# State-space stage without loops, gate logits as columns of its last product, both experts chosen for all rows at once in the dispatch

## The chip, the cores and the metric

One core of one Trainium2 chip runs the whole kernel in one launch. The metric is the device time of one execution in microseconds (us). The engines are TensorE (PE; its weight loads are PEld), VectorE (DVE), ScalarE (ACT), GpSimd (POOL) and SyncE (SP), which only issues transfers here.

## The reference

```python
h = _L0_tok_ref(x, ...)                        # attention over 16 frames per position, merges them to 8
h = h + _L0_attn_ref(_layernorm(h), ...)       # state-space block (Mamba): two norms, W_in, conv, scan, gate, RMS norm, W_out, + its input
h = h + _L0_ffn_ref(_layernorm(h), ...)        # 8 experts, each row takes the best 2 by the logits x @ w_gate
h = h + _L1_attn_ref(_layernorm(h), ...)       # linear attention with decay
h = h + _L1_ffn_ref(_layernorm(h), ...)        # 3 experts, each sequence of 32 rows takes the best 1

# of _L0_ffn_ref:
router_logits = x @ w_gate                     # w_gate: 192 x 8
top_p, top_i = top_k(softmax(router_logits), 2); top_p = top_p / sum(top_p)
```

There are 2048 rows of 192 columns, so 16 tiles of 128 rows.

## The kernel before

The kernel runs in stages, and a barrier of all engines stands between them: merging the frames (`merge_frames`), the projections and the convolution (`project_in`), the state space (`state_space`), the dispatch of row and expert pairs (`pair_dispatch`) and the first experts (`experts`), the linear attention, a second dispatch and the second experts. In each stage every engine has its own program. The order within a program is written as a list of pairs of a lag and a step: `pipelined` (L101) counts a number t up, and at each t it issues, in the order of the list, each step for the tile t - lag. A step waits for semaphores that other engines raise; an engine works through its program strictly in order, so whatever stands behind a wait waits too. With `straight=True` the program is written out; without it the middle part is a loop of two tiles.

In `merge_frames` DVE computes mean and variance of each row (`sum_rows`, `moments`, L600 to L607). POOL's `roots` (L651, lag 4) takes two roots in five operations: L656 and L657 add constants, L659 takes the power, L661 and L662 make the shift and the factor. ACT's list begins with `norm` (L525, lag 5), which needs the shift, and goes on with `add_normed`, `take_u`, `exponent`, `take_probs` and `take_h` (L520). TensorE's `steps` (L486, lag 7) multiplies the row normed twice with the 6 columns of `w_dt`, and DVE's `take_dt` (L614) adds a bias.

In `state_space` SP copies each tile of `xbc` to `xbc_tile` (L850), TensorE makes the decay sums and turns the tile (`decay_and_bc`, L867), ACT takes exponents and squares, POOL spreads `dt_a`, sums squares and takes two roots (L1042, L1047), and DVE carries the rest: `mask_bc`, `times_dt`, `mixing`, `add_skip`, `gate`, `mean_square`, `residual`, `sum_rows`, `moments`, `norm` (L957 to L1007). After `norm`, TensorE turns the row again (`turn`, L900), multiplies with `w_gate` (`route`, L907), and DVE finds the best two of 8 logits tile by tile in five instructions (L1009 to L1029). ACT also makes the high parts of the expert weights for the first five experts (`high_weights`, L941).

The dispatch (L1155) is a chain of small DVE operations; `then` (L1158) makes each wait for the one before. At the start of `experts` DVE makes the low parts of the expert weights (`low_weights`, L1474), four experts ahead of the first rows and four behind them (L1484, L1478); the first product (`up`, L1420) waits for all eight. POOL gathers the rows of each tile by an indirect transfer (L1380).

Of the kernel before, what the change touches and what calls it, by code (L numbers as in the profile page):

```python
# [145 lines left out]
def build(nc, dram):  # L146

    with ExitStack() as ctx:
# [16 lines left out]
        with ExitStack() as late:  # L165
            w = ExpertMemory(nc, late)
            with ExitStack() as first:
                w.hold_first(nc, first)
# [42 lines left out]
class Memory:  # L211


    def __init__(self, nc, ctx, sb):
# [10 lines left out]
        self.top = sb("top", [P, TILES * 2])  # L225
        self.pick = sb("pick", [P, TILES * 2])
        self.w_out = sb("w_out", [P, 3, D])
# [3 lines left out]
        self.w_qkv = sb("w_qkv", [HD + 1, 2, QKV])  # L231
        self.w_fc_high_ready = ctx.enter_context(nc.semaphore("w_fc_high_ready"))
# [50 lines left out]
class ExpertMemory:  # L283
# [13 lines left out]

    def hold_first(self, nc, ctx):
        self.low_ready = ctx.enter_context(nc.semaphore("w_fc_low_ready"))
# [37 lines left out]
def merge_frames(nc, dram, m, s, banks):  # L337
# [4 lines left out]
    with ExitStack() as ctx:  # L342
# [32 lines left out]
        w_dt = sb("w_dt", [HD, 2, NH])  # L375
# [7 lines left out]
        ps_dt = banks[7][:, 0:NH]  # L383
# [13 lines left out]
        ut_ev, ut_kept, ut_low, dt_out, w_high = (sem(n) for n in ("ut_out", "ut_high_ready", "ut_low_ready", "dt_out", "w_in_high_ready"))  # L397
# [3 lines left out]
        with nc.Block() as block:  # L401
# [16 lines left out]
            def _(pe):  # L418
# [36 lines left out]
                def bias_row(t):  # L455

                    if t.i == 0:
                        pe.wait_ge(m.w_in_loaded, 16)
                        for ch in range(2):
                            last = nc.tensor.matmul(ps_dtb, p["ln_b"][0:HD, ch:ch + 1].to_broadcast([HD, P]), w_in[:, ch, NIN - NH:NIN], start=ch == 0, stop=ch == 1)  # L460
# [15 lines left out]
                def turn_u(t):  # L476
# [3 lines left out]
                    if t.i == 0:  # L480
                        pe.wait_ge(dt_ready, 3)
# [4 lines left out]
                def steps(t):  # L486
# [3 lines left out]
                    need(pe, dt_out, t.i)  # L490
# [7 lines left out]
            def _(act):  # L498
                act.dma_start(m.param[:, :], dram["param"]).then_inc(params, 16)
                act.dma_start(w_in, dram["w_in"].rearrange("(c p) n -> p c n", p=HD)).then_inc(m.w_in_loaded, 16)  # L500
                act.dma_start(m.w_out[:, :, :], dram["w_out"].rearrange("(c p) n -> p c n", p=P)).then_inc(m.w_out_loaded, 16)
# [37 lines left out]

                def w_in_high(t):  # L540
# [11 lines left out]
                pipelined(act, TILES, [(5, norm), (5, add_normed), (6, take_u), (1, exponent), (2, take_probs), (3, take_h), (2, w_in_high), (4, row_high_part)], 8, straight=True)  # L552

            @block.vector
            def _(dve):
# [58 lines left out]
                def take_dt(t):  # L614
                    dve.wait_ge(dt_mm, t.i + 1)
                    nc.vector.tensor_tensor(m.dt[:, t.i * NH:(t.i + 1) * NH], ps_dt, dt_b[:, :], ALU.add).then_inc(dt_out, 1)

                def w_in_low(t):
                    if t.i == 0:
                        dve.wait_ge(m.w_in_loaded, 16)  # L620
                        for ch in range(2):
                            nc.vector.tensor_scalar(w_dt[:, ch, :], w_in[:, ch, NIN - NH:NIN], p["ln_w"][0:HD, ch:ch + 1], None, ALU.mult).then_inc(dt_ready, 1)
# [5 lines left out]
                def row_low_part(t):  # L628
                    if t.i == 0:
                        dve.wait_ge(dtb_mm, 1)  # L630
                        nc.vector.tensor_tensor(dt_b[:, :], ps_dtb, p["dt_bias"], ALU.add).then_inc(dt_ready, 1)
                    if t.i < 2:
# [1284 lines left out]
```

## Time and profile before

| | us |
|---|---|
| median of 3 runs | 626.74 |
| lowest, highest | 621.67, 632.22 |
| profiled execution | 626.9 |
| its span, first to last instruction | 624.8 |

| engine | busy us | share of the span |
|---|---|---|
| PE | 513.0 | 82% |
| PEld | 449.4 | 72% |
| DVE | 359.9 | 58% |
| ACT | 242.1 | 39% |
| POOL | 220.5 | 35% |

The shares are means over stages that have different limits. The table by stage, in the section on the rows, gives each stage's busy times; timelines list instructions in order of time, with the idle time ahead of them and what ended it in square brackets.

### The profile page before, as it was taken

How to read it: one execution, taken by the hardware profiler on the slowest of the kernel's cores; microseconds unless marked ns; L12 is line 12 of the kernel's file. 1: busy time of each engine (PE TensorE's matmuls, PEld its weight loads, DVE VectorE, ACT ScalarE, POOL GpSimd, SP SyncE). 2: the span in 40 equal slices, each digit the busy share in tenths (PEclk: the TensorE clock that was granted, in tenths of full speed). 3: DMA queues.
4: the chain of work that ended last, by engine and by line, in shares of the span. 5: the costliest groups of instructions: out<-in, count | busy, mean ns of one | idle time of the engine just before them, and what ended most of it. 6: DMA issues, size and time to landing. Idle time of an engine off the chain costs nothing. (4 is left out here: it accounts for less than half of the span.)

```text
span 624.8 us, 11806 instructions
## 1 busy us (share of the span) xinstructions
PE 513.0 (82%) x3467; PEld 449.4 (72%) x3467; DVE 359.9 (58%) x1116; ACT 242.1 (39%) x579; POOL 220.5 (35%) x332
## 2 busy tenths in 40 slices
PE   4999699949989612999999999996487852999995
PEld 3677578838878502899999999995376742899894
DVE  2566458778979796444545445453556643445543
ACT  1478756654755250222222222222435541232230
POOL 1245500016966420212122121202867313566641
PEclk9999879968989655999999999999679995999999
DMA  9993000014231260131131311111325321122210
GB/s 261 246 204 57 2 1 1 0 42 127 84 107 51 70 278 7 38 98 39 49 92 45 96 39 51 39 33 39 101 65 177 96 78 44 46 65 64 64 52 19
DMA packets 39766, 47.84 MB, mean 77 GB/s; under 512 B 5633, under 2 KB 33618, under 8 KB 39586
## 3 DMA queue, kind: packets, MB, share of 16 engines
q1 hardware_dynamic: 32754, 33.48, 19.1%
q0 software_dynamic: 6000, 12.30, 7.5%
q10 hardware_dynamic: 960, 1.38, 0.8%
q8 instruction: 31, 0.51, 0.4%
q14 instruction: 21, 0.17, 0.1%
HBM read 31.56 MB, written 10.32 MB: 67 GB/s over the span
## 5 line engine op out<-in xcount | busy, mean ns | idle before, releaser
L1469 ACT ACTIVATE hidden_room<-psum 128x768 f32<-128x768 f32 x57 | 46.2, 811 | 206.7 <-PE psum L1429 190.5
L1380 POOL DMA_INDIRECT rows_in<-x,token x57 | 56.0, 983 | 175.4 <-PE psum L1407 155.0
L1513 DVE TENSOR_TENSOR rows_turned<-psum,rows_turned 128x128 fp32r<-128x128 f32 x57 | 16.7, 292 | 121.9 <-ACT rows_turned L1462 92.2
L1451 PE MATMUL psum<-w_proj,hidden_room 128*128 x468 | 82.6, 326 | 1.1 <-DVE hidden_room L1504 1.1
L1451 PEld LDWEIGHTS psum<-w_proj,hidden_room 128*128 128x128 f32 x468 | 75.1, 190 | 1.4 <-issue 1.3
L1429 PE MATMUL psum<-w_fc_high,rows_turned 128*128 x234 | 64.1, 356 | 8.3 <-DVE w_fc_low L1476 8.0
L1504 DVE COPY hidden_room<-psum 128x512 f32<-128x512 f32 x114 | 58.3, 552 | 4.1 <-PE psum L1438 1.4
L1429 PEld LDWEIGHTS psum<-w_fc_high,rows_turned 128*128 128x128 f32 x234 | 39.2, 192 | 12.6 <-issue 8.9
L705 PE MATMUL psum<-w_fc_high 97*128 (+3 forms) x192 | 47.2, 409 | 0.6 <-PEq L401 0.6
L1438 PE MATMUL psum<-const,hidden_room 128*128 128x128 f32 x342 | 46.8, 273 | 1.1 <-ACT hidden_room L1469 1.1
L788 DVE SCALAR_TENSOR_TENSOR conv_out<-psum,param,conv_out 128x496 f32<-128x496 f32 (+2 forms) x60 | 41.6, 715 | 8.0 <-ACT conv_out L727 6.6
L705 PEld LDWEIGHTS psum<-w_fc_high 97*128 97x128 f32 (+1 forms) x192 | 37.9, 198 | 9.6 <-issue 0.7
L1438 PEld LDWEIGHTS psum<-const,hidden_room 128*128 128x128 f32 x342 | 40.8, 141 | 3.0 <-ACT hidden_room L1469 1.8
L1650 POOL DMA_INDIRECT expert_rows<-y,slot x32 | 32.4, 1011 | 29.3 <-POOLq L185 21.3
L1429 PE MATMUL psum<-w_fc_low,rows_turned 128*128 x156 | 40.7, 343 | 0.0
L1451 PE MATMUL psum<-w,hidden_room 128*128 x216 | 38.5, 328 | 1.7 <-DVE hidden_room L1504 1.7
L1451 PEld LDWEIGHTS psum<-w,hidden_room 128*128 128x128 f32 x216 | 34.6, 190 | 2.7 <-issue 2.4
L1039 POOL TENSOR_TENSOR dt_a_upto<-const,dt_a 128x192 f32<-128x192 f32 x16 | 9.9, 621 | 69.3 <-POOLq L692 59.6
L1429 PE MATMUL psum<-w_high,rows_turned 128*128 x108 | 30.4, 364 | 2.3 <-DVE rows_turned L1514 1.9
L1429 PEld LDWEIGHTS psum<-w_fc_low,rows_turned 128*128 128x128 f32 x156 | 27.3, 193 | 1.5
L1406 PE MATMUL psum<-const,rows_in 128*128 128x128 f32 x57 | 16.0, 281 | 13.8 <-DVE rows_in L1508 13.8
L1462 ACT ACTIVATE rows_turned<-psum 128x256 fp32r<-128x256 f32 x57 | 21.5, 378 | 15.1 <-PE psum L1407 15.1
(279 smaller groups left out, 1103.9 us busy)
## 6 DMA issues: line engine op xcount, KB each, us to landing
xbc_tile<-xbc SPq DMA_DIRECT2D x16, 320.0 KB, 2.8
w_proj<-in_w_proj SPq DMA_DIRECT2D x1, 4608.0 KB, 14.4
y<-rows_out SPq DMA_DIRECT2D x39, 96.0 KB, 1.6
sz<-in_x SPq DMA_DIRECT2D x16, 192.0 KB, 7.3
w_fc_low<-in_w_fc SPq DMA_DIRECT2D x2, 1536.0 KB, 32.3
w_fc_low<-in_w_fc SPq DMA_DIRECT2D x1, 2304.0 KB, 19.4
w<-in_w SPq DMA_DIRECT2D x3, 576.0 KB
x<-xf_tile SPq DMA_DIRECT2D x16, 96.0 KB, 1.6
```

The costliest lines, as they stand in the source:

```text
L705: last = nc.tensor.matmul(bank_of[kind][c][:, :], s.w_parts[0:k, w, half, ch * P:(ch + 1) * P], s.ut_parts[0:k, u, half, bass.ds(j * SB, SB)],
L788: nc.vector.scalar_tensor_tensor(full[:, :, back_by:], src[:, :, :BLK - back_by], p["conv_w"][:, 4 * c + 3 - back_by:4 * c + 4 - back_by], ...
L1380: nc.gpsimd.indirect_dma_start(out=x[:, t.odd, 0:D], out_offset=None, in_=src, in_offset=bass.IndirectOffsetOnAxis(ap=tile_token[:, t.i:t. ...
L1406: nc.tensor.transpose(ps_x[:, 0, :], x[:, t.odd, 0:P], c["ident"])
L1429: last = nc.tensor.matmul(ps_h[t.odd][:, at:at + width], xt[0:k, t.odd, x_part, :], w_up[w_part][0:k, bass.ds((e * 2 + block_of) * HID + a ...
L1438: last = nc.tensor.transpose(ps_t[ch // 4][:, (ch % 4) * P:(ch % 4 + 1) * P], hid[:, t.odd, ch * P:(ch + 1) * P], c["ident"])
L1451: last = nc.tensor.matmul(ps_y, ht[:, t.odd, ch, :], w_down[:, bass.ds((e * HC + ch) * D, D)], start=ch == 0, stop=ch == HC - 1)
L1462: act.activation(xt[:, t.odd, FIRST:STACK + 1, :], ps_x, ACT.Identity).then_inc(x_out, 1)
L1469: act.activation(hid[:, t.odd, :], ps_h[t.odd], gelu).then_inc(act_done, 1)
L1504: nc.vector.tensor_copy(ht[:, t.odd, chunks, :], ps_t[n]).then_inc(t_out, 1)
L1513: nc.vector.tensor_tensor(xt[:, t.odd, REST, :], ps_x[:, 0, :], xt[:, t.odd, FIRST, :], ALU.subtract).then_inc(x_low, 1)
L1650: nc.gpsimd.indirect_dma_start(out=y[:, t.i % AHEAD, k, :], out_offset=None, in_=dram["y1"], in_offset=bass.IndirectOffsetOnAxis(ap=m.slot ...
```

## The change

Four places change. In `merge_frames` the gate weights, with their column mean taken off, are set beside `w_dt` as 8 more columns, so that `steps` also gives the logits of the row normed twice; POOL makes the ratio of the residual's row to that one (`ratio`), and ACT scales the logits by it into 8 columns behind the row in `m.h` (`take_logits`). In `state_space` `w_out` gets 8 more columns, `w_out` times the centred gate weights, so that `project_out` and `residual` carry the logits along; `turn`, `route` and the five instructions per tile go. The stage is written out in full, the tile of `xbc` is read in place, three places in PSUM are doubled, the two roots are taken by one POOL operation two tiles apart, and DVE makes the low parts of the weights of the first five experts. In the dispatch DVE finds the best two of 8 logits for all 16 tiles at once. In `experts` three experts' low parts are left, one ahead of the rows of the first tile and two behind them.

```diff
 # merge_frames, TensorE
-                    need(pe, dt_out, t.i)
+                    need(pe, logits_out, t.i)
                     for ch in range(2):
                         last = nc.tensor.matmul(ps_dt, ut[:, t.odd, ch, :], w_dt[:, ch, :], start=ch == 0, stop=ch == 1)
...
 # merge_frames, ACT
+                def take_logits(t):
+                    act.wait_ge(dt_out, t.i + 1)
+                    act.wait_ge(ratio_set, t.i + 1)
+                    act.activation(m.h[:, t.i, D:], ps_dt[:, NH:], ACT.Identity, scale=ratio[:, t.odd:t.odd + 1]).then_inc(logits_out, 1)
...
-                pipelined(act, TILES, [(5, norm), (5, add_normed), (6, take_u), (1, exponent), (2, take_probs), (3, take_h), (2, w_in_high), (4, row_high_part)], 8, straight=True)
+                pipelined(act, TILES, [(5, norm), (5, add_normed), (6, take_u), (1, exponent), (2, take_probs), (3, take_h), (2, w_in_high), (4, row_high_part), (7, take_logits)], 8, straight=True)
...
 # merge_frames, POOL, at the end of roots(t)
                     nc.gpsimd.tensor_scalar(more[:, t.odd:t.odd + 1], root[:, t.odd, 0:1], 1.0, None, ALU.add).then_inc(shift_set, 1)
+                    pool.wait_ge(shift_set, 2 * (t.i + 1))
+                    need(pool, logits_out, t.i - 1)
+                    nc.gpsimd.tensor_scalar(ratio[:, t.odd:t.odd + 1], root[:, t.odd, 1:2], ve[:, t.odd, 1:2], more[:, t.odd:t.odd + 1], ALU.mult, ALU.mult).then_inc(ratio_set, 1)
...
 # state_space, SP
-                pipelined(sp, TILES, [(8, store), (0, copy_tile)], 12)
+                pipelined(sp, TILES, [(9, store)], 10, straight=True)
 # state_space, TensorE
-                pipelined(pe, TILES, [(6, add_squares), (3, mix_time), (9, turn), (10, route), (5, project_out), (1, decay_and_bc)], 12)
+                pipelined(pe, TILES, [(6, add_squares), (3, mix_time), (5, project_out), (1, gate_through_w_out), (1, decay_and_bc)], 7, straight=True)
 # state_space, ACT
-                pipelined(act, TILES, [(2, decays), (5, squares), (9, take_turned), (3, skips), (3, high_weights)], 12, straight=True)
+                pipelined(act, TILES + MS_TO_VAR, [(2, decays), (6, with_eps), (5, squares), (3, skips), (3, high_weights)], 7, straight=True)
 # state_space, DVE
+                    nc.vector.tensor_copy(m.rstd2[:, t.i:t.i + 1], rms[:, (t.i + MS_TO_VAR) % 4, 1:2])
...
+                def low_weights(t):
+                    e = t.i - 6
+                    if 0 <= e < E1_EARLY:
+                        of_one = slice(e * 2 * HID, (e + 1) * 2 * HID)
+                        dve.wait_ge(m.w_fc_high_ready, e + 1)
+                        nc.vector.tensor_tensor(m.w_fc_low[:, of_one], m.w_fc[:, of_one], m.w_fc_high[:, of_one], ALU.subtract).then_inc(m.w_fc_low_ready, 1)
...
-                pipelined(dve, TILES, [(2, mask_bc), (7, residual), (11, take_logits), (2, times_dt), (6, mean_square), (11, best), (7, sum_rows), (2, mixing),
-                                       (11, best_index), (11, keep_top), (7, moments), (4, add_skip), (11, keep_index), (8, norm), (4, gate)], 12)
+                pipelined(dve, TILES, [(2, mask_bc), (7, residual), (2, times_dt), (6, mean_square), (7, sum_rows), (2, mixing), (7, moments), (4, add_skip), (4, gate),
+                                       (2, scale_w_out), (9, norm), (3, low_weights)], 10, straight=True)
 # state_space, POOL
-                pipelined(pool, TILES, [(0, spread), (5, sum_squares), (6, root_of_mean_square), (7, root_of_variance)], 12)
+                pipelined(pool, TILES + MS_TO_VAR, [(0, spread), (5, sum_squares), (6, roots)], 7, straight=True)
...
 # pair_dispatch, DVE
-        nc.vector.tensor_tensor(one_hot[:, :, :], m.pick[:, :].unsqueeze(1).to_broadcast([P, E1, cols]),
-                                c["iota"][:, 0:E1].unsqueeze(2).to_broadcast([P, E1, cols]), ALU.is_equal)
-        top = m.top[:, :].rearrange("p (i k) -> p i k", k=2)
-        then(nc.vector.tensor_tensor(m.gate[:, :, 1], top[:, :, 1], top[:, :, 0], ALU.subtract))
+        nc.vector.tensor_scalar(from_end[:, :], c["iota"][:, 0:E1], float(E1), None, ALU.subtract)
+        of_pair = one_hot[:, :, :].rearrange("p e (i k) -> p k i e", k=2)
+        for k in range(2):
+            among = rest[:, :, :] if k else logits
+            then(nc.vector.reduce_max(high[:, k, :], among, AX_X))
+            then(nc.vector.tensor_tensor(hot[:, :, :], among, high[:, k, :].unsqueeze(2).to_broadcast(wide), ALU.is_equal))
+            then(nc.vector.tensor_tensor(hot[:, :, :], hot[:, :, :], from_end[:, :].unsqueeze(1).to_broadcast(wide), ALU.mult))
+            then(nc.vector.tensor_reduce(pick[:, k, :], hot[:, :, :], AX_X, ALU.min))
+            then(nc.vector.tensor_tensor(of_pair[:, k, :, :], pick[:, k, :].unsqueeze(2).to_broadcast(wide), from_end[:, :].unsqueeze(1).to_broadcast(wide), ALU.is_equal))
+            if k == 0:
+                then(nc.vector.scalar_tensor_tensor(rest[:, :, :], of_pair[:, 0, :, :], -3e38, logits, ALU.mult, ALU.add))
...
+        then(nc.vector.tensor_tensor(high[:, 1, :], high[:, 1, :], high[:, 0, :], ALU.subtract))
+        nc.vector.tensor_tensor(m.gate[:, :, 1], high[:, 1, :], m.rstd2[:, :], ALU.mult).then_inc(gate_set, 1)
...
 # experts, DVE
-                for e in range(n_exp // 2, n_exp):
+                for e in range(E1_EARLY + 1, n_exp):
                     low_weights(e)
...
-            for e in range(n_exp // 2):
-                low_weights(e)
+            low_weights(E1_EARLY)
```

## Rows read from the trace of the kernel before

**Rows 1.** Table by stage: length, busy time (instructions) by engine, PEclk, DMA share, GB/s

```profile
0.00:81.20 81.20, 65.97 (x637) 49.55 (x637) 41.13 (x192) 47.43 (x137) 28.12 (x87) 0.94 0.65 148
135.00:216.70 81.70, 70.52 (x528) 61.56 (x528) 68.56 (x259) 41.10 (x103) 53.64 (x97) 0.86 0.29 85
216.70:230.60 13.90, 1.81 (x34) 1.40 (x34) 12.57 (x32) 9.63 (x17) 1.33 (x3) 0.50 0.85 341
```

**Rows 2.** Timeline of ACT in the frames: start, us, engine, line, operation

```profile
38.34 0.55 ACT L528 ACTIVATE normed_twice<-h,minus_mean_times_roots,roots 128x192 f32<-128x192 f32 x1
...
61.73 0.55 ACT L528 ACTIVATE normed_twice<-h,minus_mean_times_roots,roots 128x192 f32<-128x192 f32 x1 [0.35 <-POOL one_more L662]
...
65.01 0.55 ACT L528 ACTIVATE normed_twice<-h,minus_mean_times_roots,roots 128x192 f32<-128x192 f32 x1 [0.39 <-POOL one_more L662]
...
67.06 0.41 ACT L523 ACTIVATE h<-psum,h_bias 128x192 f32<-128x192 f32 x1
...
75.44 0.55 ACT L528 ACTIVATE normed_twice<-h,minus_mean_times_roots,roots 128x192 f32<-128x192 f32 x1 [0.25 <-POOL one_more L662]
```

**Rows 3.** Timeline of POOL in the frames, first and last operation of one tile

```profile
63.10 0.21 POOL L656 TENSOR_SCALAR var_eps<-bn_mean_var 128x1 f32<-128x1 f32 x1 [1.40 <-DVE bn_mean_var L607]
...
64.76 0.22 POOL L662 TENSOR_SCALAR one_more<-roots 128x1 f32<-128x1 f32 x1
```

**Rows 4.** Table by stretch, columns as in rows 1: frames, drain, state space, attention

```profile
50.00:60.00 10.00, 10.00 (x127) 7.94 (x123) 6.64 (x34) 8.13 (x26) 4.94 (x16) 1.00 0.18 25
...
66.00:72.20 6.20, 4.28 (x34) 3.02 (x33) 3.17 (x17) 5.08 (x17) 3.55 (x12) 1.00 0.00 1
72.20:81.20 9.00, 4.85 (x22) 4.57 (x22) 2.58 (x11) 4.34 (x12) 2.74 (x8) 0.50 0.00 0
464.00:508.00 44.00, 35.10 (x252) 31.43 (x251) 27.51 (x116) 25.34 (x87) 21.79 (x26) 1.00 0.41 120
...
182.00:188.00 6.00, 6.00 (x31) 5.64 (x27) 3.42 (x14) 2.00 (x6) 2.23 (x5) 0.50 0.27 82
```

**Rows 5.** DVE timeline of the state space; last row: idle TensorE ahead of L874

```profile
156.79 0.28 DVE L959 TENSOR_TENSOR bc_masked<-psum,const 128x128 f32<-128x128 f32 x1
...
160.26 0.28 DVE L959 TENSOR_TENSOR bc_masked<-psum,const 128x128 f32<-128x128 f32 x1
...
171.77 0.29 DVE L959 TENSOR_TENSOR bc_masked<-psum,const 128x128 f32<-128x128 f32 x1
...
175.78 0.28 DVE L959 TENSOR_TENSOR bc_masked<-psum,const 128x128 f32<-128x128 f32 x1
...
211.16 0.38 DVE L1007 TENSOR_SCALAR xf_tile<-h,bn_mean_var,columns 128x192 f32<-128x192 f32 x1
...
215.10 0.17 DVE L1029 CAST pick<-top_index 128x2 f32<-128x2 uint32 x1
...
  DMA xbc_tile<-xbc: 8.6, 9
```

**Rows 6.** Timelines of DVE and of TensorE behind the dispatch

```profile
230.59 6.76 DVE L1476 TENSOR_TENSOR w_fc_low<-w_fc_low,w_fc_high 128x1536 fp32r<-128x1536 f32 x4
...
246.25 0.58 PE L1429 MATMUL psum<-w_fc_high,rows_turned 128*128 x1 [8.05 <-DVE w_fc_low L1476]
```

**Rows 7.** One line's instructions, the copy of three columns: min/median/max ns

```profile
L1771 ACT ACTIVATE h<-psum x16: 163/164/166, 451.2 to 507.3; 128x3 f32<-128x3 f32 x16
```

**Rows 8.** One line's instructions: the products with w_out, min/median/max ns

```profile
L893 PE MATMUL psum<-w_out,y_gated x96: 326/326/667, 147.8 to 206.7; 128*128 128x192 f32 x96
```

**Rows 9.** Timeline of DVE in the dispatch

```profile
216.73 0.43 DVE L1163 TENSOR_TENSOR one_hot_pairs<-pick,const 128x256 bf16<-128x256 f32 x1 [1.46 <-PEq L164]
...
217.28 0.69 DVE L1167 TENSOR_TENSOR_SCAN running_pairs<-one_hot_pairs 128x256 f32<-128x256 bf16 x1
...
219.54 0.42 DVE L1180 TENSOR_TENSOR places_pairs<-running_pairs,bases_pairs 128x256 f32<-128x256 f32 x1
```

**Rows 10.** One line's instructions: root of the mean square, min/median/max ns

```profile
L1045 POOL TENSOR_TENSOR columns<-columns,const x16: 543/578/1272, 152.6 to 207.7; 128x1 f32<-128x1 f32 x16
```

More of the change, by code:

```diff
@@ L224, in __init__ @@
         self.dt_a = sb("dt_a", [P, TILES * NH])
-        self.top = sb("top", [P, TILES * 2])
-        self.pick = sb("pick", [P, TILES * 2])
-        self.w_out = sb("w_out", [P, 3, D])
+        self.rstd2 = sb("rstd2", [P, TILES])
+        self.w_out = sb("w_out", [P, 3, D + E1])
         self.w_gate = sb("w_gate", [HD, 2, E1])
@@ L374, in merge_frames @@
         shift = sb("minus_mean_times_roots", [P, 2, 2])
-        w_dt = sb("w_dt", [HD, 2, NH])
+        w_dt = sb("w_dt_and_gate", [HD, 2, NH + E1])
+        ratio = sb("residual_to_normed", [P, 2])
         dt_b = sb("dt_bias_all", [P, NH])
@@ L817, in state_space @@
         sqs = sb("y_squares_summed", [P, 2, 2, P])
-        col = sb("columns", [P, 2, 8])
+        under = sb("under_roots", [P, 2, 2])
+        rms = sb("root_mean_square", [P, 4, 2])
         st = sb("bn_sums2", [P, 2, 6])
-        mv = sb("bn_mean_var2", [P, 2, 2])
+        mv = sb("bn_mean_var2", [P, 4, 2])
         xf = sb("xf_tile", [P, 2, D])
-        xft = sb("xf_turned", [HD, 2, 2, P])
-        lg = sb("logits", [P, 2, E1])
-        top = sb("top8", [P, 2, 8])
-        ix = sb("top8_index", [P, 2, 8], U32)
@@ L842, in state_space @@
-        row_sent = [sem("xf_sent_even"), sem("xf_sent_odd")]
-        def row(t, i):
-            return t[:, bass.ds(i, 1), 0:D].rearrange("p a d -> p (a d)")
+        wo_t = sb("w_out_turned", [HD, 2, 3, P])
+        warm = sb("exp_warm2", [P, 1])
+        ps_d = [ps[:, b, 0:NH * BLK] for b in (0, 7)]
+        ps_g = [ps[:, b, 0:P] for b in (1, 6)]
+        ps_x = [ps[:, b, P:P + DI] for b in (1, 6)]
+        ps_y = [ps[:, 2 + o, 0:DI].rearrange("p (c t) -> p c t", c=3) for o in range(2)]
+        ps_o = [ps[:, 4 + o, 0:R] for o in range(2)]
@@ L1093, in pair_dispatch @@
     last = cols - 1
+    logits = m.h[:, :, D:]
+    wide = [P, TILES, E1]
     one_hot = sb("one_hot", [P, E1, cols], BF16)
@@ L1107, in pair_dispatch @@
     token_in_tile = sb("token_in_tile", [P, cols, T1], F16)
+    scratch, at_most = room[:, cols * (P + T1) // 2:], TILES * E1
+    hot, rest = (scratch[:, n * at_most:(n + 1) * at_most].rearrange("p (i e) -> p i e", e=E1) for n in range(2))
+    high, pick = (scratch[:, 2 * at_most + n * cols:2 * at_most + (n + 1) * cols].rearrange("p (k i) -> p k i", k=2) for n in range(2))
+    from_end = scratch[:, 2 * at_most + 2 * cols:2 * at_most + 2 * cols + E1]
     minus_iota = sb("minus_iota", [P, P])
```

245 lines of the change are left out of this document (121 added, 124 removed).

## The prediction

> **What bounds the kernel now.** I read the table by stage first, because the change touches four stages that hardly overlap. Merging the frames ends at about 81 us, the projections run to 135 and are untouched, the state-space stage runs to 216.7, the dispatch to 230.6 [rows 1], and then TensorE stands still until the first expert product. Each has a limit of its own.
>
> In the first stage the timeline of ACT shows a step of 3.28 us (61.73 to 65.01), and in each one ACT waits for POOL before `norm` (L528) [rows 2]. POOL's five operations per tile take 1.66 us from first start to last start (63.10 to 64.76), and ACT's `norm` follows at 65.01: 1.91 us from POOL's start to ACT's [rows 3]. TensorE is filled as well (10.00 of 10.00 us) [rows 4]. So the loop through POOL and ACT is the one to watch.
>
> The state-space stage is DVE's: from one `mask_bc` to the next is 3.47 us before the logits join and 4.01 after [rows 5]. On top, TensorE waited 8.6 us for the copies of `xbc` [rows 5].
>
> In the dispatch DVE works in one chain (12.57 of 13.90 us) [rows 1]. After it the first expert product waits 8.05 us for `w_fc_low`, four subtractions ahead of the rows and four behind them, each four 6.76 us [rows 6].
>
> **The change part by part.** *Frames.* Added: a copy of 8 logits per tile on ACT (`take_logits`, lag 7, last in ACT's step), one more POOL operation (`ratio`) behind the five, and eight more columns in the dt product. The columns and the one-time gate mean are hidden: they are narrow or happen once, far ahead of the first `turn_u`; uncovered they would be some tenths of a us. What matters is a wait. `ratio` of tile i waits for the logits of tile i-2, because `ratio` has two buffers. Those logits are ACT's last work in the step that begins with `norm(i)`. Behind `ratio(i)` in POOL's queue stand the five operations of tile i+1, and for these waits `norm(i+1)`, the first work of ACT's next step. POOL used to do them a step ahead; now they must fit between two ACT steps. That is a closed loop: norm, rest of ACT's step, logits, `ratio`, five operations, next norm.
>
> Its length: 2.05 us from `norm` to `take_h` when nothing waits (65.01 to 67.06) plus 0.41 for `take_h` [rows 2]; the logits copy, not in the trace, by the nearest row 0.16 (128x3 out of PSUM) [rows 7]; `ratio` like L662, 0.22; then 1.91 [rows 3]. Sum 4.75, and with about 0.05 for the hand-over between engines 4.8. Against 3.28 that is 1.5 per tile. Nothing covers it: ACT has no other work until `norm`. The least that I can give copy and `ratio` together is nothing, which leaves 4.37; the most, 0.41 each as for `take_h`, gives 5.2.
>
> It holds for `norm` of tiles 3 to 15. Tile 3: today at 38.34, right behind the `take_h` ahead of it [rows 2]; new 38.34 + 0.16 + 0.22 + 1.91 = 40.6. Then nine full periods of 4.8 (43.2), and three of about 4.3, since in the drain one after another of the exponent, the probabilities and `take_h` falls away (12.9): `norm(15)` at 96.7 instead of 75.44 [rows 2], +21.3. Of the tail behind it (75.44 to 81.2) some 2 us fall away, since the turns of tiles 13 and 14 that queue there today will be done. **+19.5 us at full clock.**
>
> *The clock in that stage.* TensorE would be idle for 1.5 of 4.8 us, busy for about 68%. The nearest row is the drain of this same stage: busy 4.28 of 6.20 us at granted clock 1.00, and right behind it the clock was lost. The attention stage kept 1.00 with 35.10 of 44.00. At 0.50, TensorE was busy all of its time [rows 4]. At the low level, 1.2 GHz, a product that takes 326 ns took up to 667 [rows 8], so TensorE's step of at most 3.28 us becomes at most 6.7 and can outlast the loop's 4.8; I take 5.5, between the two. The share is that of the drain, 69%, where the clock was lost after some 6 us, so I let half of the 13 periods run at the low level: 13 x 0.5 x 0.7 = **+4.5 us** (0 to 13 x 1.9 = 25).
>
> *State space.* Removed on DVE: the five logit operations, 4.01 - 3.47 = 0.54 us a step, and two stretched steps behind the copies of `xbc`, whose wait is gone (the tile is read where it lies; the 16 copies of 320 KB leave SP's queue). Of the 8.6 us of that wait I give DVE half, 4, and 1 more at the start, where tile 0 waits for its copy. The logits were in some ten full steps: 5.4. Behind the last row the string of indices goes: `norm` of the last tile starts at 211.16, the last index at 215.10 [rows 5]; now the store of the last row ends the stage, at half of that distance by my estimate, 2.5. Together 12.9. Added on DVE: five subtractions of 6.76/4 = 1.69 us [rows 6], 8.5; `rstd2` is copied and `gate` stands right behind the `add_skip` that it waits for, about 0.15 in each of 16 steps, 2.4; the scaling of `w_out` moves from the start into DVE's third step and costs what it saves. Together 10.9, so **-2 us**. ACT, POOL and TensorE have less to do in a step than DVE's 3.6 (5.3 with a subtraction), and hide there; without that cover, should TensorE lose its clock, a step costs up to 0.5 more. Bounds: -5 if all of the copies' wait comes back, +4 if DVE's step stretches to 4. The second buffers for `ps_d`, `ps_g`, `ps_x` are worth something in the first steps only.
>
> *Dispatch.* One comparison (L1163) and one difference go; from the start of the first to the scan behind them is 0.55 [rows 9]. Eleven operations over 128 elements and a small one come, each waiting for the one before. The nearest row, 256 elements, is 0.42 [rows 9]; half the elements give at least 0.21, at most 0.42; I take 0.29 and 0.04 for the wait: 3.7. The two gate operations stand ahead of `token` and delay the chain by 0.35. All of it is on the path. **+3.5 us** (2.6 to 5.0).
>
> *Experts.* One subtraction instead of four stands ahead of the first rows, two instead of four behind them: 5 x 1.69 = 8.45 us less ahead of a product that waits for the last of them [rows 6]. The rows of tile 0 are in by then, with little to spare, so I count **-8.2** (-7 to -8.5). Late next are the rows themselves.
>
> Sum: 19.5 + 4.5 - 2 + 3.5 - 8.2 = +17.3. The profiled execution took 626.9 us (span 624.8, 2.1 around it), the median of the runs is 626.74; so **644 us**, 2.8% more.
>
> **A rule that speaks against the moved subtractions.** POOL's root of the mean square takes 543 ns at least and 1272 at most [rows 10]. The Trainium skill, SBUF — State Buffer, section "SBUF: two separate sides", says that DVE and GpSimd share one pair of ports under an exclusive lock, and that a DVE operation with two SBUF inputs and a GpSimd operation that reads SBUF block each other for the whole instruction. By that rule the subtractions would hold POOL up as `mix` does; the spread in these rows agrees with it. The sum would be the third rival's 651 by it, and 644 by the steps of DVE as they are.
>
> **The rivals.** *1. The loop holds but TensorE keeps its clock.* For it: the attention stage at 80% busy never lost it. Against: the drain at 69% did [rows 4]. Without the 4.5 us: 639.7 us, on the border of 2%; 636 if the state space gains 5.
>
> *2. The wait is met in time* (the other side). Place: POOL, ahead of `ratio`. It decides if logits arrive before POOL would start tile i+1 anyway, which needs ACT to be through its step in 3.28 - 1.91 - 0.22, about 1.1 us after `norm`; ACT needs 2.46 [rows 2], so I see no room. Price: without the frames' terms 626.9 - 2 + 3.5 - 8.2 = 620 us, 1% less.
>
> *3. POOL and DVE hold each other up in the state space.* Place: the five steps with a subtraction of 1.69 us. POOL's slow root costs 0.7 more than the quick one [rows 10]; if each of two waits per step costs that and DVE passes it on, 5 x 1.4 = 7 us: the stage ends at +5 instead of -2, 651 us. It decides once POOL's step exceeds DVE's 5.3. Against: the DVE step was regular beside a POOL that was busy 53.64 of 81.70 us [rows 1].
>
> That unrolling brings nothing by itself I hold likely; the frames are unrolled already and run evenly.
>
> **How the numbers follow.** Forecast 0.52, rival 1 0.28, rival 2 0.06, rival 3 0.14. Range 633 to 653: from rival 1 with the best state space to rival 3; outside lie rival 2 and about 0.1 at the ends. The forecast alone: 640 to 649. A measurement of this kernel can tell about 2% from no change (the three runs lie 1.7% apart), which is 639.3 us here. Slower: 0.47 of the forecast, half of rival 1, nearly all of rival 3, 0.68 with a margin. Faster by 2% needs rival 2 and six us more: 0.04. The rest, 0.28, within.
>
> **What the profile after would show.** The steps of `norm` in the frames near 4.8 us (or 5.5), with ACT idle some 2.2 us before each behind POOL, and POOL idle behind ACT's logits; the stage ends near 105. TensorE's clock below 1.00 in 45 to 95 us. `mask_bc` every 3.6 us, 5.3 in five steps. Twelve small DVE operations ahead of the scan. The first expert product about 7.5 us behind the end of the dispatch instead of 15.6. I am wrong if `norm` still comes every 3.2 us, or if the state space ends more than 5 us earlier, counted from its own start.

## The result: slower by 5.3%, nearly twice the loss that was forecast

The changed kernel takes 660.42 us (median; 652.77 to 665.78) where the kernel before takes 629.48 beside it: a ratio of 1.053, 95% interval 1.045 to 1.061. The forecast was 644 us, 2.8% more, with a range of 633 to 653: the direction was right, and the size was not. (The ratios here leave out executions that something else disturbed, so they are not always the quotient of the medians.) The profiled execution has a span of 654.9 us, 30.1 more than before.

The table by stage of the changed kernel: length, then busy time and instructions of TensorE, its weight loads, VectorE, ScalarE and GpSimd, then granted clock, DMA share and GB/s. Its rows are the frames, the projections, the state space and the dispatch, to be read against [rows 1].

```profile
0.00:110.40 110.40, 85.08 (x641) 63.25 (x641) 41.37 (x194) 49.67 (x153) 33.79 (x103) 0.70 0.47 109
110.40:164.50 54.10, 47.77 (x194) 38.37 (x195) 43.30 (x67) 35.78 (x59) 0.30 (x1) 0.91 0.00 0
164.50:248.70 84.20, 60.49 (x450) 55.48 (x448) 71.69 (x185) 39.49 (x105) 48.09 (x66) 0.84 0.06 20
248.70:266.80 18.10, 1.80 (x34) 1.40 (x34) 16.39 (x43) 9.70 (x17) 1.35 (x3) 0.50 0.65 262
```

The frames are 29.2 us longer (110.4 against 81.2) with the same number of TensorE instructions but for four. Projections and state space together are 2.8 longer (248.7 - 110.4 = 138.3 against 216.7 - 81.2 = 135.5), the dispatch 4.2 (18.1 against 13.9). From its end to the first expert product it is 8.3 us less (274.15 - 266.8 = 7.35, against 246.25 - 230.6 = 15.65), and all that follows, whose code is the same, takes 2.2 more in this execution. 29.2 + 2.8 + 4.2 - 8.3 + 2.2 = 30.1. The first expert product on TensorE's timeline, with the idle time that was 8.05 us before [rows 6]:

```profile
274.15 0.58 PE L1455 MATMUL psum<-w_fc_high,rows_turned 128*128 x1 [4.71 <-DVE w_fc_low L1502]
```

The timeline of ScalarE in the frames, two steps in which TensorE still has room and, from 55.71 on, a later one (start, duration, line and operation; in brackets the idle time ahead of it and what ended it):

```profile
39.56 0.55 ACT L530 ACTIVATE normed_twice<-h,minus_mean_times_roots,roots 128x192 f32<-128x192 f32 x1 [2.48 <-POOL one_more L674]
...
44.64 0.55 ACT L530 ACTIVATE normed_twice<-h,minus_mean_times_roots,roots 128x192 f32<-128x192 f32 x1 [2.47 <-POOL one_more L674]
...
46.69 0.41 ACT L525 ACTIVATE h<-psum,h_bias 128x192 f32<-128x192 f32 x1
46.99 0.26 ACT L546 ACTIVATE h<-psum,residual_to_normed 128x8 f32<-128x8 f32 x1
49.73 0.55 ACT L530 ACTIVATE normed_twice<-h,minus_mean_times_roots,roots 128x192 f32<-128x192 f32 x1 [2.48 <-POOL one_more L674]
...
55.71 0.55 ACT L530 ACTIVATE normed_twice<-h,minus_mean_times_roots,roots 128x192 f32<-128x192 f32 x1 [2.46 <-POOL one_more L674]
...
58.38 0.42 ACT L525 ACTIVATE h<-psum,h_bias 128x192 f32<-128x192 f32 x1 [0.52 <-PE psum L475]
...
61.47 0.55 ACT L530 ACTIVATE normed_twice<-h,minus_mean_times_roots,roots 128x192 f32<-128x192 f32 x1 [2.52 <-POOL one_more L674]
```

The timeline of GpSimd in the second of these steps:

```profile
47.43 0.35 POOL L677 TENSOR_SCALAR residual_to_normed<-roots,var_eps,one_more 128x1 f32<-128x1 f32 x1 [2.82 <-ACT h L546]
47.86 0.21 POOL L668 TENSOR_SCALAR var_eps<-bn_mean_var 128x1 f32<-128x1 f32 x1
...
49.47 0.22 POOL L674 TENSOR_SCALAR one_more<-roots 128x1 f32<-128x1 f32 x1
```

This is the loop that the prediction drew: the logits (46.99) release `ratio` (47.43, after 2.82 us of idle GpSimd), five operations follow, and the last of them releases the next `norm`, after 2.48 us of idle ScalarE. A step is 5.08 and 5.09 us where it was 3.20 and 3.28 in turn, 3.24 in the mean (the prediction read only the longer of the two [rows 2]). Later it is 5.76 (55.71 to 61.47), and now `take_h` also waits, for TensorE. The stretches of the frames say why (columns as in the table by stage):

```profile
30.00:35.00 5.00, 4.90 (x67) 3.88 (x67) 4.20 (x18) 3.54 (x10) 2.32 (x6) 1.00 1.03 204
...
40.00:45.00 5.00, 3.24 (x37) 2.58 (x37) 2.14 (x11) 2.49 (x10) 1.91 (x6) 0.90 1.03 207
45.00:50.00 5.00, 4.01 (x29) 3.21 (x30) 1.91 (x9) 2.49 (x10) 1.91 (x6) 0.50 1.06 208
...
60.00:70.00 10.00, 10.00 (x72) 7.47 (x72) 3.80 (x19) 5.03 (x17) 3.15 (x10) 0.50 0.01 3
70.00:80.00 10.00, 10.00 (x74) 8.21 (x73) 3.30 (x18) 4.49 (x15) 3.80 (x12) 0.50 0.00 0
```

TensorE, full until 35 us, is busy 3.24 of 5 us once the loop turns, and the granted clock falls from 1.00 to 0.50 (2.4 to 1.2 GHz) there. After that its own work fills the step (10.00 of 10.00 us), so it stays busy, and still the clock does not come back before the projections in this execution.

### The profile page after: what moved, and what is told of

The parts are those of the page before. It is cut to its first block and busy times, and to the rows that moved or that the text cites. A ratio compares the mean times of both kernels' runs of the same rounds, so it can differ in the third digit from the quotient of the medians.

```text
span 654.9 us, 11554 instructions
## 1 busy us (share of the span) xinstructions
PE 527.3 (81%) x3393; PEld 460.8 (70%) x3393; DVE 358.2 (55%) x1051; ACT 243.6 (37%) x597; POOL 221.7 (34%) x318
## 5 line engine op out<-in xcount | busy, mean ns | idle before, releaser
L1675 POOL DMA_INDIRECT expert_rows<-y,slot x32 | 34.1, 1066 | 29.3 <-POOLq L184 21.3
L921 PE MATMUL psum<-w_out,y_gated 128*128 128x200 f32 x96 | 23.0, 383 | 14.0 <-issue 12.1
L921 PEld LDWEIGHTS psum<-w_out,y_gated 128*128 128x128 f32 x96 | 17.8, 211 | 17.0 <-issue 13.6
```

The source lines that it names most:

```text
L921: last = nc.tensor.matmul(ps_o[t.odd], yg[:, t.odd, ch, :], m.w_out[:, ch, :], start=ch == 0, stop=ch == 2)
L1675: nc.gpsimd.indirect_dma_start(out=y[:, t.i % AHEAD, k, :], out_offset=None, in_=dram["y1"], in_offset=bass.IndirectOffsetOnAxis(ap=m.slot ...
```

## Experiments

Eleven kernels. Each ratio stands against the kernel before, run on the same chip in the same rounds.

**The wait taken away.** The changed kernel with four buffers for the ratio:

```diff
-ratio = sb("residual_to_normed", [P, 2])
+ratio = sb("residual_to_normed", [P, 4])
-need(pool, logits_out, t.i - 1)
+need(pool, logits_out, t.i - 3)
```

(and `ratio[:, t.i % 4]` where it is written and read)

> Four buffers for the ratio instead of two: GpSimd's ratio of tile i waits for the logits of tile i-4, which ScalarE has copied two steps earlier; all the added work stays. Loop theory (the wait through ScalarE's logits copy, and the clock lost behind it, made the frames 29 us longer): norm comes every 3.3 us again, TensorE stays filled and at full clock until the drain, the stage ends near 83 us instead of 110.4, and the kernel takes about 633 us, 27 less than the changed kernel. Rival, the added work itself (0.26 us of ScalarE and 0.43 of GpSimd per tile): steps of 3.9 to 4.0, end near 90, 641 us. Rival, the clock by itself (TensorE's work at the low clock, 5.7 us a step, sets the stage, and it falls for a reason other than the loop): steps of 5.7, end near 108, 656 to 660 us.

Measured: 628.23 us, ratio 0.996 (0.990 to 1.002). The timeline of ScalarE, one step:

```profile
54.66 0.55 ACT L530 ACTIVATE normed_twice<-h,minus_mean_times_roots,roots 128x192 f32<-128x192 f32 x1 [0.19 <-POOL one_more L674]
...
57.57 0.26 ACT L546 ACTIVATE h<-psum,residual_to_normed 128x8 f32<-128x8 f32 x1
58.02 0.55 ACT L530 ACTIVATE normed_twice<-h,minus_mean_times_roots,roots 128x192 f32<-128x192 f32 x1 [0.18 <-POOL one_more L674]
```

Two stretches of the frames, columns as in the table by stage:

```profile
40.00:60.00 20.00, 20.00 (x234) 15.31 (x232) 13.11 (x65) 16.77 (x54) 11.30 (x36) 1.00 0.58 111
...
70.00:80.00 10.00, 7.53 (x32) 5.91 (x32) 3.35 (x15) 7.04 (x20) 4.58 (x15) 0.50 0.00 0
```

The step is 3.36 us with all of the added work in it, TensorE is full at clock 1.00 until the drain, and the stage ends near 82. In the kernel before, two steps take 6.48 us; its `norm` two steps ahead of the one at 65.01 [rows 2]:

```profile
58.53 0.55 ACT L528 ACTIVATE normed_twice<-h,minus_mean_times_roots,roots 128x192 f32<-128x192 f32 x1 [0.39 <-POOL one_more L662]
```

So the added operations cost 0.12 us a step, and 1.9 us from `norm` of tile 1 to that of tile 15 (45.44 against 43.57); the wait, with the clock that it loses, made the rest of the 29 us. Both rivals fall.

**The wait alone, without the work.** The kernel before, with the same loop closed by one wait:

```diff
 pool.wait_ge(mv1, t.i + 1)
+if t.i >= 3:
+    pool.wait_ge(h_out, min(t.i + 2, TILES))
```

> The kernel before with one wait added and no work: GpSimd's roots of tile i wait for take_h of tile i+1, which closes the same loop without logits, ratio and columns. Loop theory: a step is 2.05 + 0.41 + 0.18 + 1.91 = 4.55 us instead of 3.28, 12 steps give +15, about 644 us if TensorE keeps its clock; with TensorE busy 72% the clock may fall, then steps of about 5.5 and up to 655 us. If the added work and not the wait made the frames longer: 629 to 632 us.

Measured: 655.84 us, ratio 1.040 (1.024 to 1.056). The timeline of ScalarE, two `norm`s:

```profile
52.80 0.55 ACT L528 ACTIVATE normed_twice<-h,minus_mean_times_roots,roots 128x192 f32<-128x192 f32 x1 [2.01 <-POOL one_more L664]
...
57.27 0.55 ACT L528 ACTIVATE normed_twice<-h,minus_mean_times_roots,roots 128x192 f32<-128x192 f32 x1 [2.01 <-POOL one_more L664]
```

A later stretch of its frames:

```profile
60.00:70.00 10.00, 9.80 (x82) 7.25 (x82) 3.69 (x20) 4.33 (x13) 3.12 (x10) 0.67 0.00 0
```

4.47 us a step against the 4.55 that were added up from rows, and the clock falls here too. One wait, with no work, gives most of the loss.

**The clock apart from the loop.** The changed kernel with five extra products a tile (eight in the drain) where TensorE stood idle:

```diff
-pe.wait_ge(pt_ev, t.i + 1)
 need(pe, c_ev, t.i)
 need(pe, b_done, t.i)
+if t.i >= 4:
+    for n in range(5 if t.i < 13 else 8):
+        nc.tensor.matmul(banks[4][:, 0:D], c["ident"], x[:, t.i, 0, :], start=True, stop=True)
+pe.wait_ge(pt_ev, t.i + 1)
```

> The changed kernel with five extra products of 192 columns per tile on TensorE (eight in the drain), put where it stood idle in the frames, ahead of the wait for probs_t; they are overwritten by the next product. The loop stays. Loop theory with the clock as a second term: the clock stays at 1.00, norm comes every 5.1 us right through instead of 5.7 in the later steps, and the stage ends near 105 instead of 110.4; about 655 us. If the low clock, not the loop, sets the step: steps near 3.5, end near 90, 640 us. If filling does not hold the clock: the extra products cost about 2.7 us a step at the low clock, steps of 8 us, 680 us.

Measured: 654.53 us, ratio 1.040 (1.029 to 1.050). A stretch of the frames:

```profile
70.00:80.00 10.00, 10.00 (x100) 8.19 (x99) 4.56 (x22) 5.15 (x18) 3.66 (x13) 1.00 0.01 2
```

ScalarE's timeline, two `norm`s:

```profile
65.97 0.55 ACT L533 ACTIVATE normed_twice<-h,minus_mean_times_roots,roots 128x192 f32<-128x192 f32 x1 [2.48 <-POOL one_more L677]
...
71.10 0.55 ACT L533 ACTIVATE normed_twice<-h,minus_mean_times_roots,roots 128x192 f32<-128x192 f32 x1 [2.52 <-POOL one_more L677]
```

The clock holds at 1.00, and the step stays at 5.1 us: the loop sets it, not the clock. From `norm` of tile 4 to that of tile 15 it is 55.57 us here (55.80 to 111.37) and 59.51 in the changed kernel (44.64 to 104.15): the clock was worth 3.9 us in the frames. The last `norm` here, and the last of the changed kernel:

```profile
111.37 0.55 ACT L533 ACTIVATE normed_twice<-h,minus_mean_times_roots,roots 128x192 f32<-128x192 f32 x1 [2.46 <-POOL one_more L677]
```

```profile
104.15 0.55 ACT L530 ACTIVATE normed_twice<-h,minus_mean_times_roots,roots 128x192 f32<-128x192 f32 x1 [2.46 <-POOL one_more L674]
```

The stage as a whole ended behind the 105 us of the expectation, because this execution began late (`norm` of tile 1 at 38.32, see below) and because the step in which the extra products begin took 7.79 us.

**The moved subtractions put back** between dispatch and experts, four ahead of the first rows and four behind:

```diff
-(2, scale_w_out), (9, norm), (3, low_weights)], 10, straight=True)
+(2, scale_w_out), (9, norm)], 10, straight=True)
...
-    low_weights(E1_EARLY)
+    for e in range(4):
+        low_weights(e)
```

> The changed kernel with the five early subtractions of w_fc_low taken out of the state-space stage and put back between the dispatch and the experts, four ahead of the first rows and four behind. Theory: the subtractions cost 9.1 us of VectorE in the state space and about 1.4 more by stretching gate beside GpSimd, and they save 8.3 us before the first expert product, so the state space gets 10 us shorter, the wait of the first expert product goes from 4.7 back to 8.0 us, and the total is 1 to 2 us less, 659 us. Rival, GpSimd and VectorE hold each other up through the subtractions: the state space gets 13 us shorter or more, 655 us. Rival, hidden: the state space gets at most 4 us shorter, 665 us.

Measured: 662.63 us, ratio 1.052 (1.041 to 1.063), the ratio of the change itself. From the first `mask_bc` to the dispatch it is 73.9 us (174.93 to 248.86) against 81.3 (167.44 to 248.76): 7.4 less, not 10; the idle time ahead of the first expert product goes from 4.71 to 8.05 us, and product and dispatch lie 8.3 us further apart. So the move gains 0.9 us in the traces, too little for the times to tell. Five subtractions cost less than the 9.1 us that they run; the rival that GpSimd and VectorE hold each other up through them falls. They do so elsewhere. From this kernel, VectorE's timeline, a `gate`:

```profile
205.92 0.89 DVE L1008 TENSOR_TENSOR y_gated<-x_skip,sz 128x384 f32<-128x384 f32 x1
```

and GpSimd's, the `spread` beside it:

```profile
205.88 0.51 POOL L1051 TENSOR_TENSOR dt_a_upto<-const,dt_a 128x192 f32<-128x192 f32 x1
```

`gate` takes 0.56 us by itself. Where `spread` started 0.03 or 0.04 us ahead of it, it takes 0.89 or 0.90, in seven of this kernel's steps and in three of the changed one's: 4 x 0.33 = 1.3 of the 2.6 us that are missing from the 10. Another 0.7 went into tile 2's step (3.49 us against 2.82); where the remaining 0.6 went stays open.

The frames of this kernel are those of the changed one, and here the clock did come back inside them, and was lost again. Three stretches:

```profile
55.00:60.00 5.00, 5.00 (x39) 4.27 (x39) 1.28 (x8) 2.38 (x8) 1.91 (x6) 0.50 0.01 3
68.00:72.00 4.00, 2.00 (x30) 1.29 (x27) 0.99 (x6) 2.33 (x9) 1.36 (x4) 1.00 0.01 2
85.00:90.00 5.00, 5.00 (x37) 3.76 (x38) 2.20 (x11) 2.70 (x9) 1.29 (x6) 0.50 0.02 5
```

The two steps of `norm` that begin at 69.64 and 74.73 us take 5.09 and 5.10 us, the loop's length; those ahead of them and behind take 5.71 to 5.99.

**`gate` moved away from `spread`** (on the kernel with four ratio buffers, as all that follow):

```diff
-(4, add_skip), (4, gate), (2, scale_w_out), (9, norm), ...
+(4, add_skip), (9, norm), (4, gate), (2, scale_w_out), ...
```

> The run with four ratio buffers, and in VectorE's order of the state space norm of tile i-9 put between add_skip and gate again, as before the change. Theory: gate behind add_skip meets GpSimd's spread and takes 0.89 us instead of 0.56 in the steps where both run, and waits 0.05 us for add_skip; apart, gate takes 0.56 in every step, the steps with a subtraction stay at 5.3, and from the first mask_bc to the dispatch it is 2 to 3 us less than the 79.1 of the run with four buffers; 626 us in all. Rival, gate is stretched by the place in the stage and not by spread: the sum of the 16 gates stays near 10.5 us and the total at 628.

Measured: 626.87 us, ratio 0.996 (0.992 to 1.000). `gate` takes 0.55 us in every step from the sixth on, so its place did it; but the first steps keep 0.75 to 0.89, and the stage is 78.4 us against 79.1: 0.8 less, not 2 to 3. In the kernel that it is built on only three gates took 0.89 or 0.90 us.

**Two subtractions behind the last `norm`**, and four buffers for `xf_tile` (indexed by `t.i % 4`, with four semaphores):

```diff
-if 0 <= e < E1_EARLY:
+if 0 <= e < EARLY_IN_STEPS or t.i >= TILES:
```

(EARLY_IN_STEPS is 3; the last two are called behind VectorE's pipelined steps)

> The run with four ratio buffers, with two of the five early subtractions put behind the last norm, where VectorE waits 3.3 us for the dispatch, and four buffers for xf_tile instead of two, so that the last norms do not wait for their stores (1.3 us). Theory: two steps go from 5.3 back to 3.7, and the tail keeps its length, so the state space gets 3.3 + 1 = about 4 us shorter and the kernel takes 624 us. Rival, the 3.3 us ahead of the dispatch are not free for VectorE, or end with the subtractions: the tail gets 3 us longer and the total stays at 628.

Measured: 631.56 us, ratio 1.001 (0.995 to 1.008). The stage is 75.8 us against 79.1 (148.54 to 224.38): 3.3 less, where about 4 were expected, and the tail keeps its length (19.1 against 19.3). But the total did not follow, as far as its interval can tell; in this profile the frames ended 9 us later than in the kernel that it is built on. That is taken up below.

**Extra products in the drain of the frames**, to keep the clock for the projections:

```diff
+def fill(t):
+    if t.i >= TILES - 7:
+        for n in range(4 if t.i < TILES - 4 else 8):
+            nc.tensor.matmul(ps_qk[0][:, 0, :], c["ident"], x[:, t.i, 0, 0:2 * G], start=True, stop=True)
```

> The run with four ratio buffers, with extra products (overwritten or never read) on TensorE in the last seven steps of the frames, where it runs out of work. Theory: the granted clock stays at 1.00 from 70 to 90 us, where it was 0.50 to 0.56, the drain gets 1 to 2 us shorter, and the projections start at full clock, 2 to 3 us less; together 3 to 4 us, 625 us. Rival, the clock falls anyway at the change of stage: no change, 628 us, or more where the extra products run at the low clock.

Measured: 633.48 us, ratio 1.008 (1.004 to 1.013). The granted clock is 1.00 through 100 us, and it is worth nothing: from the projections' first operation on ScalarE (`exp_A`) to the first `mask_bc` it is 57.0 us (93.11 to 150.12), as long as without the extra products (82.50 to 139.49), where the clock is 0.56 from 80 to 90 us. And `exp_A` itself comes later, 4.7 us behind the frames' last copy of `ut_tile` instead of 3.4.

**All three:**

> The three edits together on the run with four ratio buffers. If each gives what its theory says and they don't touch one another: 2.5 + 4 + 3.5 = 10 us less than 628, 618 us, 2% faster than the kernel before. If gate was stretched by something else and the clock falls anyway: 624 us.

Measured: 633.85 us, ratio 1.010 (1.005 to 1.016). The loss goes with the drain's products: the other two edits without them come to 1.002 (below). The intervals overlap, so this is likely and not shown.

**The two that shortened the state space, and then the start.** In seven of the ten profiles so far (all but before, changed, and four ratio buffers) the frames began late: `norm` of tile 1 at 38 to 39 us instead of 30 to 32. A product with the bias column of `probs_t` takes 0.42 us at the start, as it does at 0.50 in the changed kernel's frames, and 0.28 later, as at 1.00; the first that takes 0.28 comes at 20 to 27 us in those three profiles and at 37 to 45 in the others. So the next three were the two edits alone, the same with nine extra products (the expectations say ten) in TensorE's idle time ahead of 16 us, and the kernel before with those nine:

```diff
+def warm(out, n):
+    for _ in range(n):
+        nc.tensor.matmul(out, c["ident"], c["ident"][:, 0:out.shape[-1]], start=True, stop=True)
 pe.wait_ge(early, 16)
+warm(ps_qk[0][:, 0, :], 2)
```

(two more behind the first transpose, two ahead of each of the first two `score`s, one ahead of the first `mix_frames`)

> Four ratio buffers, norm between add_skip and gate, and two subtractions behind the last norm with four xf_tile buffers, without the extra products of the drain. In the traces the one edit gave 0.8 us and the other 3.3 of the 79.1 us from the first mask_bc to the dispatch. Theory: both add, 75.0 us, and the kernel takes 624 us, about 1% less than the kernel before; where TensorE comes to full clock only at 37 us instead of 20, 7 to 9 us more in that execution. Rival: the two edits overlap and give 3 us together, 626 us.

> The same with ten extra products on TensorE in the first 16 us (overwritten by the next product), where it waits for the first tiles of x and for ScalarE and VectorE. In all profiles its products take 0.42 us instead of 0.28 until 20 us, and in most until 37. Theory: busy without a gap it comes to full clock by 16 us in every execution, norm of tile 1 at 30 us or before instead of 38, the kernel takes 617 to 620 us and the executions lie within 1%. Rival: the clock rises when it rises, whatever TensorE does in the first 16 us; 624 us and the same spread.

> The kernel before with the same ten extra products at the start, nothing else. If the late full clock at the start is what spreads the runs of this kernel by 3%, it takes about 624 us with the executions closer together, 1% less than without; if not, 630 us.

Measured: 626.74 us, ratio 1.002 (0.996 to 1.008); 622.19 us, ratio 0.998 (0.994 to 1.003); and the kernel before with the nine products 621.07 us, ratio 0.994 (0.989 to 0.998). TensorE's timeline of the second:

```profile
15.53 0.42 PE L453 MATMUL psum<-const,probs 128*64 128x128 f32 x1
15.75 0.64 PE L420 MATMUL psum<-const 128*128 128x128 f32 x2
16.32 0.71 PE L461 MATMUL psum<-probs_t,wv_turned 64*128 64x128 f32 x2
16.86 0.28 PE L462 MATMUL psum<-param,probs_t 64*128 64x1 f32 x2
```

With the nine products in its first gaps, TensorE runs this product in 0.28 us from 16.9 us on, and from 16.5 in the kernel before; `norm` of tile 1 comes at 29.44 us, against 37.43 without the nine, and the profiled spans are 619.6 and 627.6. ScalarE's timeline with and without them, and TensorE's product without them:

```profile
29.44 0.55 ACT L540 ACTIVATE normed_twice<-h,minus_mean_times_roots,roots 128x192 f32<-128x192 f32 x1
```

```profile
37.43 0.55 ACT L530 ACTIVATE normed_twice<-h,minus_mean_times_roots,roots 128x192 f32<-128x192 f32 x1
```

```profile
30.88 0.42 PE L452 MATMUL psum<-param,probs_t 64*128 64x1 f32 x2
```

The rival, that the clock rises when it will, becomes unlikely: all ten executions of the kernel before with the nine products took at most 626.1 us, against twelve of 29 without them. But only one execution of each kernel was traced, and three others began early without the products. The two edits together took the stage to 79.1 us, not 75.0: the steps of tiles 1 and 2 were 4.26 and 3.49 us in that execution against 2.55 and 2.50 in the kernel they are built on (below), and the later steps went to 4.06.

## Why the prediction was right in its sign and wrong in its size

What failed is the size of two terms. The frames were to cost 24.0 us and cost 29.2: the loop's step, the drain and the tail were each put too short. The state space was to give back 2 and, with the projections, cost 2.8: the logits' share was put too high, and a new product and a meeting of two engines were put at nothing. The mechanism in the frames, the wait that closes a loop through ScalarE and GpSimd, is the one that was forecast. So the second rival, a wait met in time, falls (GpSimd stands idle 2.82 us ahead of `ratio`), and so does the first, a clock that holds (0.50 from 45 us on).

**The loop** was found, and its place and its members are as told. Its length was mis-sized: 5.09 us, not 4.8. By the rows: 2.05 from `norm` to `take_h`, 0.30 to the logits, 0.44 to `ratio`, 0.43 to the five operations, 1.87 to `norm`. The terms that failed are the two that the trace of before did not have: the copy with the hand-over behind it (0.44, where 0.16 and 0.05 were put in) and `ratio` (0.43, where L662's duration of 0.22 stood in for duration and gap). What was added at `take_h` was 0.11 too much. The upper bound given, 5.2, would have held it. Nine steps make 2.6 us.

**The drain** was to shorten to 4.3 a step, because work falls away. It took 4.95 even at full clock (96.53 to 101.48 in the kernel with the extra products): the logits copy then waits for `dt`, and the chain from `norm` over the copy of u to the dt product, which that work had hidden, is as long. The row, from the changed kernel:

```profile
101.42 0.27 ACT L546 ACTIVATE h<-psum,residual_to_normed 128x8 f32<-128x8 f32 x1 [0.56 <-DVE dt L624]
```

That is 2.0 us. The tail behind the last `norm` did not get 2 us shorter but 0.5 longer (6.3 against 5.8): 2.5 more.

**The clock** in the frames was forecast at +4.5 and is worth 3.9, much as told: half of the steps (six) took 0.56 to 0.89 us more than 5.09. That the two agree is in part luck. The prediction let half of the steps run at the low level; nearly all of them did (0.50 from 45 us to the end of the stage), and it cost time only in the six in which TensorE's work outlasts the loop.

Against these, `norm` of tile 3 came at 39.56 and not 40.6 (the start was the quicker one): 24 + 2.6 + 2.0 + 2.5 - 0.6 - 1.1 = 29.4, measured 29.2 (0.2 is the prediction's own sum: 21.3 less 2 is 19.3, not 19.5).

**The state space** was to gain 2 and lost 2.8 with the projections. Right: the wait for the copies of `xbc` is gone (4.0 us in the steps of tiles 12 and 13: 5.52 and 6.55 us then, 5.67 with a subtraction and 3.65 now), a plain step is 3.66, one with a subtraction 5.33 to 5.91. Wrong: the logits' 0.54 was counted in ten steps, and only six of those steps lie in the part where VectorE sets the pace; net of the copies that were added it is 0.35 in each. From the last `mask_bc` to the dispatch it is 1.8 us less (19.2 against 21.0), where 2.5 were counted. `gate` was not seen to meet `spread` (10.5 us in all instead of 9.3). And a wait appeared at tile 1, where the prediction counted a gain at the start. The product ahead of it:

```profile
167.20 2.56 PE L891 MATMUL psum<-w_gate,w_out_turned 96*128 96x8 f32 x12
```

(TensorE's timeline of the changed kernel), and VectorE's `mask_bc` of tile 1 behind it:

```profile
171.71 0.29 DVE L984 TENSOR_TENSOR bc_masked<-psum,const 128x128 f32<-128x128 f32 x1 [2.64 <-PE psum L902]
```

The new one-time product of `w_gate` with `w_out` stands on TensorE ahead of tile 1's products. It was counted nowhere; at the low clock (0.50 in this stretch) it takes 2.56 us, and tile 1's step is 4.27 us instead of 2.35. Where the clock rose in that stretch (the kernel with four ratio buffers: 1.78 us for it) the step was 2.55. The added product lies in both; what the kernel would take without it no run shows.

**The third rival** (GpSimd and VectorE hold each other up, 651 us) named the right mechanism at the wrong place. At the subtractions it is for the most part GpSimd that waits. A subtraction on VectorE's timeline of the changed kernel, and GpSimd's sum of squares beside it:

```profile
200.24 2.07 DVE L1041 TENSOR_TENSOR w_fc_low<-w_fc_low,w_fc_high 128x1536 fp32r<-128x1536 f32 x1
```

```profile
201.07 1.56 POOL L1068 TENSOR_TENSOR y_squares_summed<-y_squares 128x128 f32<-128x128 f32 x1 [0.38 <-ACT y_squares L953]
```

GpSimd's sum, 0.46 us by itself, took 1.56 and ended 0.3 us behind the subtraction; GpSimd had room for it. VectorE paid at `gate`, about 1.3 us in all, and 0.3 at this subtraction, ahead of which `spread` had started (200.12; the other four take 1.74 or 1.75): not 7. The Trainium skill, SBUF — State Buffer, section "SBUF: two separate sides", says that whichever of two such operations starts first holds the ports for its whole length; both pairs of rows agree with it to 0.14 us (in the pair with the subtractions put back, `spread` ends at 206.39, and `gate` at 206.81 where 0.56 more would be 206.95; in the pair here the subtraction ends at 202.31, and the sum at 202.63 where 0.46 more would be 202.77).

**The dispatch** took 4.2 us more, against 3.5 (2.6 to 5.0). Ahead of the scan there are 4.55 us (248.76 to 253.31). Nine of the added operations come every 0.3 to 0.4 us, as forecast; two comparisons whose result is laid out for the scan in bf16 take 0.71 each. VectorE's timeline, the first of them and the operation behind it:

```profile
250.13 0.71 DVE L1188 TENSOR_TENSOR one_hot_pairs<-hidden_room 128x128 bf16<-128x128 f32 x1
250.87 0.37 DVE L1190 SCALAR_TENSOR_TENSOR hidden_room<-one_hot_pairs,h 128x128 f32<-128x128 bf16 x1
```

**The experts**: -8.3 against -8.2. **The rest** of the kernel, forecast at nothing, took 2.2 us more in this execution; the other profiles have 377.0 to 380.9 us for it, whichever kernel, so this says nothing of the change.

**The range.** The errors by step are +5.2, +4.8, +0.7, -0.1 and +2.2, nearly all of one sign, and 644 became 656.7 in the profiled execution. The loop's step and the state space lay within bounds that the prediction had given; for the drain and the tail (4.5 us together) it gave none, and the gate product and `gate` beside `spread` it had not counted. The range of 633 to 653 was made from the rivals and left out that the upper ends of several terms may come together.

**What the change is worth without the loop:** nothing that can be measured. With the ratio's four buffers 628 us against 632 (ratio 0.990 to 1.002); in the traces, what the first expert product gains (8.3) is spent in the dispatch (4.2), the frames (1.1), projections and state space (0.8) and the rest, whose code is the same (1.9). No version of the changed kernel is faster than before beyond its interval; the kernel before with nine products at the start is, by 0.6%, well under the 2% that was named as what can be told from no change.

## What to carry to other kernels

When an edit makes an early engine wait for the last work of another engine's step, follow the ring: if what is queued behind the wait feeds that other engine's next step, two buffers turn two overlapped chains into one, and the step becomes their sum; two more buffers of one column each removed it here. Price an operation that the trace does not have with its hand-over, not its duration alone, and when several costs are bounded from above, let the range reach to where most of them are high. A one-time product counts too when TensorE has just lost its clock and something waits behind it.

## What was not expected of the hardware

- After the clock fell between 42 and 47 us, TensorE was busy 10.00 of 10.00 us from 50 to 80 us at 0.50 and did not get it back until the projections. The same frames in the kernel with the subtractions put back had it again (1.00 from 68 to 72 us) and lost it again, and in the kernel with the wait alone it went down and up too (0.65 to 0.67 between 50 and 80 us). With the same loop and five more products a tile it stood at 1.00 through 100 us, into the drain. What decides when it comes back no run here shows.
- At the start TensorE ran its products in 0.28 us from 20 to 27 us on in three traced executions and only from 37 to 45 in eight others, 8 us of the total (37.43 against 29.44 for `norm` of tile 1); with nine products in its gaps it was 16 to 17 us in the one trace of each of the two kernels tried. The Trainium skill, TensorE: Matmul & The Clock Gate, section "Part 1: The HAM clock gate", says that how much runs at the low clock at a kernel's start varies from run to run; the traces agree. The profile shows 1.00 as the granted clock in that stretch, while durations are those of the low level (0.42 against 0.28 us).
- The clock kept through the drain of the frames brought the projections nothing (57.0 us to the first `mask_bc` with it and without).
